# A graph kernel: counts before gates, bases in pieces, half of a tile's counts on ScalarE, and 17 blocks of a scatter moved to the first node stage

## The chip, the cores and the metric

The kernel runs on one core of one Trainium2 chip, whose engines work side by side: TensorE (PE; its weight loads are PEld), VectorE (DVE), ScalarE (ACT), GpSimd (POOL) and SyncE (SP). They share an on-chip memory of 128 partitions and wait for each other on semaphores. DMAs are issued by SP, ACT or POOL, each with a queue of its own, and moved by 16 DMA engines. The metric is the device time of one execution in microseconds (us); less is better.

## The reference

Four graph layers on 50000 nodes of 48 channels and 50000 edges (src, dst); after each layer comes the sum with x and a layer norm. Cut to what the change touches:

```python
# layer 0: sums over edges by dst
ci = rsqrt(max(out_deg, 1)); cj = rsqrt(max(in_deg, 1))
agg = segment_sum(x[src] * ci[src][:, None], dst) * cj[:, None]
h = where(in_deg[:, None] > 0, agg, x)
x = layernorm(x + relu(h @ W.T + b))
# layer 1: sums over edges by src, with a gate per edge
gate = silu(edge_attr @ W1.T + b1) @ W2.T + b2
gate = gate + adapt_logit(node_type[src], node_type[dst])
msg = gate * x[dst] * (cw(edge_weight) * node_vec[dst])[:, None]
x = layernorm(x + normed(x + segment_sum(msg, src) / tot))
```

Layer 2 sends messages by relation, layer 3 is a graph convolution with batch statistics. Neither is touched.

## The kernel before

Edges are brought into an order by window of their node, once by dst and once by src, so that each later sum is a product with a one-hot matrix. The ordering is the first stage (`sort_edges`). Edges lie as 128 partitions x 391 tiles (NT). A unit is 8 tiles (49 units), a half is four, a quarter 13 units. A key's window has a high part of 25 values (HI) and a low part of 16 (LO).

`sort_edges` has two rounds, r = 0 for dst and r = 1 for src:

- `hots_of` (VectorE, L566, L568) makes one-hots of both parts. `counts` (TensorE, L737; ScalarE copies, L852) multiplies them into counts by tile. `scan` (VectorE) reduces them (L574), waits for one small product (`sum_up`, L743), runs a prefix sum (L586) and writes the bases as a bf16 part (L591) and its rest (L593) into `ab`.
- `search` (TensorE) takes unit after unit: `turn` transposes the one-hots (L750, copied by ScalarE at L860), `look` multiplies them with the bases (L760), and `matched` compares all edges of a tile with each other (L768), which is 2 where the keys are equal. `ranks` (VectorE) counts with one operation per tile the equal ones of earlier lanes (L607), picks the base (L613, L618), and after each quarter turns ranks into row numbers (L624 to L629, semaphore `row_ready`).
- `gates` (TensorE L722, L728; ScalarE L839, L844; SP L495, L483) computes the edge gates, a call per unit, 50 in all: 8 calls ahead of the first counts, 6 ahead of the first search, one after every third unit of both searches, 3 ahead of the second.

After round 1, `hots` (VectorE, L674, L676), `degrees` (L807, L811), ScalarE's copy (L896), `types` (L820) and `picks` (L685) go over 98 groups of four tiles and give out-degrees and each edge's node type, in `extra`. Then the rows of table0 = (x * ci, 1) are built in 14 groups: load by ACT's queue (L906), product (L709), store (L915).

GpSimd does two scatters by indirect DMA, one DMA of 128 rows per tile: `pay` (4 words) into `sorted` (L528) as rows of round 0 become known, then gate and extra (52 words) into `sorted2` (L540). For the latter SP loads gate rows into one of 6 slots (L509) and ScalarE's `fill` adds the four words of `extra` (L890), in its order between the copies of L896. Each DMA group waits for the one three units earlier.

Next is the sum of layer 0 (`plain_edges`, GpSimd gathers at L1072), then `nodes0`, over 14 groups of 28 nodes per partition. VectorE: scaling (L2149), sum with the own rows (L2152), residual (L2159), mean and variance (L1933 to L1943), result (L1952). GpSimd copies x (L2120) and multiplies it by `alone` (L2124). SP first loads `rows2`, four words of each row of `sorted2` (L2091), then x (L2105). The following stage, `filter_edges`, needs `rows2` at once. Stages are parted by a barrier of all engines.

## Time and profile before

| | |
|---|---|
| median of 3 runs | 5260.48 us (5253.7 to 5261.01) |
| the profiled execution | 5253.95 us, its span 5252.2 us |
| busy: PE, DVE, POOL, ACT | 2995.6, 3431.1, 2726.9, 1056.4 us |
| sorting stage | to about 1289 us |
| sum of layer 0 | about 1298 to 1864 us |
| first node stage | 1864 to 2126 us |
| granted TensorE clock | mean 0.64 of full speed |

Times in the rows are in us from the start of the span, durations of one instruction in ns where a row says mean or min/median/max. Names with L are lines of the kernel before. A row by stretch gives its length, the busy us (and count) of PE, PEld, DVE, ACT and POOL, then the granted TensorE clock, the DMA engines' busy share and GB/s. What stands in brackets in an order of time is the idle time before the instruction and what ended it.

### The profile page before, as it was taken

How to read it: one execution, taken by the hardware profiler on the slowest of the kernel's cores; microseconds unless marked ns; L12 is line 12 of the kernel's file. 1: busy time of each engine (PE TensorE's matmuls, PEld its weight loads, DVE VectorE, ACT ScalarE, POOL GpSimd, SP SyncE). 2: the span in 40 equal slices, each digit the busy share in tenths (PEclk: the TensorE clock that was granted, in tenths of full speed). 3: DMA queues.
4: the chain of work that ended last, by engine and by line, in shares of the span. 5: the costliest groups of instructions: out<-in, count | busy, mean ns of one | idle time of the engine just before them, and what ended most of it. 6: DMA issues, size and time to landing. Idle time of an engine off the chain costs nothing. (4 is left out here: it accounts for less than half of the span.)

```text
span 5252.2 us, 60202 instructions
## 1 busy us (share of the span) xinstructions
PE 2995.6 (57%) x17781; PEld 2495.0 (48%) x17781; DVE 3431.1 (65%) x8950; ACT 1056.4 (20%) x2375; POOL 2726.9 (52%) x2445
## 2 busy tenths in 40 slices
PE   3877805541566644355554428888886636666700
PEld 2555502220466644355554425666665636666700
DVE  4787807773444448677779977777777864443489
ACT  2332201110000012000015554444441100000211
POOL 0288777776877722677730017775000047776224
PEclk9999956675555555555555557877885555555555
DMA  1110101115111152122112221111001321111113
GB/s 42 35 33 25 33 3 41 41 41 177 16 19 19 19 52 94 41 39 40 39 29 54 49 40 20 20 20 15 1 1 49 113 67 19 19 19 40 48 37 110
DMA packets 288926, 212.80 MB, mean 41 GB/s; under 512 B 212862, under 2 KB 257696, under 8 KB 288624
## 3 DMA queue, kind: packets, MB, share of 16 engines
q1 hardware_dynamic: 144784, 90.48, 7.2%
q0 software_dynamic: 75072, 50.40, 6.1%
q10 hardware_dynamic: 68768, 68.25, 3.9%
q8 instruction: 147, 2.41, 0.2%
q14 instruction: 155, 1.27, 0.1%
HBM read 129.41 MB, written 79.43 MB: 40 GB/s over the span
## 5 line engine op out<-in xcount | busy, mean ns | idle before, releaser
L1072 POOL DMA_INDIRECT last_rows<-tmp_table,keep_take x391 | 426.9, 1092 | 746.3 <-SPq L1178 627.4
L1072 POOL DMA_INDIRECT l_rows<-tmp_table,keep_take x391 | 399.7, 1022 | 564.0 <-POOLq L172 445.2
L528 POOL DMA_INDIRECT tmp_sorted<-sort_pay,sort_row x391 | 439.8, 1125 | 293.2 <-DVE sort_row L629 174.3
L1072 POOL DMA_INDIRECT l_rows<-tmp_table,l_take x391 | 432.5, 1106 | 149.4 <-issue 118.9
L1072 POOL DMA_INDIRECT gcn_rows<-tmp_table,keep_take x391 | 428.0, 1095 | 134.1 <-issue 118.9
L540 POOL DMA_INDIRECT tmp_sorted<-sort_cnt,sort_row x391 | 392.5, 1004 | 119.1 <-issue 119.1
L1093 DVE TENSOR_TENSOR l_acc<-l_acc,psum 128x49 f32 (+2 forms) x1222 | 267.7, 219 | 237.0 <-PE psum L1150 87.5
L685 DVE SCALAR_TENSOR_TENSOR sort_run<-psum,sort_early 128x392 f32<-128x392 f32 x391 | 196.8, 557 | 230.7 <-PE psum L820 230.7
L1150 PE MATMUL psum<-last_rows,last_hot_main 128*128 128x48 f32 x782 | 176.9, 413 | 225.6 <-ACTq L1084 150.1
L820 PE MATMUL psum<-sort_zw,sort_pohT 128*128 128x392 bf16 x391 | 123.3, 459 | 315.1 <-ACT sort_pohT L896 314.8
L1796 PE MATMUL psum<-l_rows,n_hot 128*128 x784 | 173.7, 414 | 203.3 <-DVE n_hot L1807 203.3
L1150 PE MATMUL psum<-gcn_rows,gcn_hot_main 128*128 128x49 f32 x782 | 176.9, 413 | 189.1 <-ACTq L1084 95.3
L1150 PEld LDWEIGHTS psum<-last_rows,last_hot_main 128*128 128x128 f32 x782 | 170.6, 330 | 231.8 <-issue 231.8
L1796 PEld LDWEIGHTS psum<-l_rows,n_hot 128*128 128x128 f32 x784 | 169.3, 331 | 207.7 <-issue 207.7
L1150 PEld LDWEIGHTS psum<-gcn_rows,gcn_hot_main 128*128 128x128 f32 x782 | 170.6, 330 | 196.0 <-issue 196.0
L1370 DVE TENSOR_REDUCE rel_best<-psum 128x96 f32<-128x768 f32 x196 | 186.2, 950 | 79.5 <-PE psum L1456 78.9
L607 DVE SCALAR_TENSOR_TENSOR sort_run<-psum,keep_before 128x128 f32<-128x128 f32 x782 | 172.3, 285 | 91.8 <-PE psum L768 91.8
L820 PEld LDWEIGHTS psum<-sort_zw,sort_pohT 128*128 128x128 bf16 x391 | 46.6, 131 | 382.3 <-ACT sort_pohT L896 344.4
L1105 DVE TENSOR_TENSOR last_hot_rest<-keep_rest_,keep_lane 128x1024 f32<-128x1024 f32 x49 | 60.0, 1225 | 251.7 <-PE psum L1169 251.7
L1528 PE MATMUL psum<-l_rows,n_hot 128*128 x784 | 173.7, 414 | 88.4 <-DVE n_hot L1549 88.4
L1105 DVE TENSOR_TENSOR gcn_hot_rest<-keep_rest_,keep_lane 128x1024 f32<-128x1024 f32 x49 | 60.0, 1226 | 247.4 <-PE psum L1169 247.4
L1150 PE MATMUL psum<-l_rows,rel_hot_main 128*128 128x48 f32 x782 | 161.6, 388 | 103.1 <-issue 98.4
(332 smaller groups left out, 9043.0 us busy)
## 6 DMA issues: line engine op xcount, KB each, us to landing
flt_gate<-tmp_sorted SPq DMA_DIRECT2D x48, 208.0 KB, 2.4
tmp_table<-n_row ACTq DMA_DIRECT2D x14, 700.0 KB, 3.3
n_x<-tmp_table SPq DMA_DIRECT2D x28, 350.0 KB, 3.2
tmp_table<-sort_hot ACTq DMA_DIRECT2D x14, 686.0 KB, 4.4
sort_hot<-in_x ACTq DMA_DIRECT2D x14, 672.0 KB, 6.8
n_x<-in_x SPq DMA_DIRECT2D x14, 672.0 KB, 4.6
tmp_table<-l_acc ACTq DMA_DIRECT2D x28, 336.0 KB, 5.1
n_x<-tmp_table SPq DMA_DIRECT2D x28, 336.0 KB, 3.0
```

Source lines behind the costliest of these rows:

```text
L528: nc.gpsimd.indirect_dma_start(out=d["sorted"], in_=pay[:, t, :], in_offset=None, out_offset=bass.IndirectOffsetOnAxis(ap=row[0][:, t:t + ...
L540: nc.gpsimd.indirect_dma_start(out=d["sorted2"], in_=load[k % SLOTS][:, i, :], in_offset=None, out_offset=bass.IndirectOffsetOnAxis(ap=row ...
L607: last = v.scalar_tensor_tensor(junk[:, i, :], ps[:, 4 + at % 2, (i - i0) * P:(i - i0 + 1) * P], 1.5, c["before"][:, :], ALU.is_gt, ALU.mu ...
L685: v.scalar_tensor_tensor(junkw[:, i, :], ps[:, 3 + (t0 + i) % 5, 0:NW], 1.0, woh[k % 3][:, i, :], ALU.mult, ALU.mult, accum_out=extra[:, t ...
L820: t.matmul(ps[:, 3 + (t0 + i) % 5, 0:NW], pohT[k % 2][:, i * P:(i + 1) * P], zw[:, :], start=True, stop=True).then_inc(z_looked, 1)
L1072: self.nc.gpsimd.indirect_dma_start(out=self.msgs[:, j * self.S:(j + 1) * self.S], out_offset=None, in_=table, in_offset=bass.IndirectOffs ...
L1093: self.nc.vector.tensor_tensor(to, to, part, ALU.add).then_inc(done, 1)
L1105: self.nc.vector.tensor_tensor(self.hot_rest[u % 2][:, 0:n, :], spread(self.o.rest[:, w0:w0 + n], P), along(self.c["lane"][:, :], n), ALU. ...
L1150: last = self.nc.tensor.matmul(PSUM_OF[self.nc][:, self.banks[u % 2], i * W:(i + 1) * W], self.hot_main[u % 2][:, i, :], self.msgs[:, (j0 ...
L1370: v.tensor_reduce(to[:, i0:i0 + n, :], ps[:, bank:bank + n, 0:NK].rearrange("p b (r j) -> p b j r", r=NR), AX, ALU.max).then_inc(chosen, 1)
L1528: last = nc.tensor.matmul(ps[:, h % 4, i * W:(i + 1) * W], hot[h % 2][:, i, :], msgs[:, bass.ds(at[i], W)], start=True, stop=True)
L1796: last = nc.tensor.matmul(ps[:, h % 4, i * W:(i + 1) * W], hot[h % 2][:, i, :], msgs[:, bass.ds(at[i], W)], start=True, stop=True)
```

## The change

- `QUARTERS` become `PIECES` of 48, 104, 120 and 119 tiles; rows become known by piece. The bases of a piece are written just before its units (`spread_bases`), in both rounds.
- On TensorE and ScalarE the first counts come before any gates. Ten calls of gates stand between them and the first search, eight ahead of the second search; none is left over.
- The second half of each unit is counted by ScalarE (`tally`): TensorE adds 2 * before - 3 by a product with the identity to the comparison, ScalarE takes Relu with a sum over the tile. The first half stays with VectorE.
- A row of gate in DRAM is 52 words. Gates are stored into its first 48, `extra` into the last four by SP (`store_extra`); the slots are loaded whole, and `fill` is gone.
- The rows of table0 have five buffers, loaded straight into the 49-word rows (`fetch`) and multiplied in place.
- Only 32 units (256 tiles) of the second scatter stay in the stage. 17 blocks (135 tiles, `LATE`) are scattered in `nodes0` by GpSimd, from rows and row numbers (`row2`) through DRAM. VectorE makes the product with `alone` there, x is not copied, and `rows2` is loaded at the end.

```diff
 CBANK = 32
-QUARTERS = ragged(NT, 13 * STEP)
+PIECES = [(0, 48), (48, 104), (152, 120), (272, NT - 272)]
 FOUR = 4
-
-
-def quarter_of(t):
-
-    return t // (13 * STEP)
+LATE = 17
+KEPT = (NU - LATE) * STEP
+
+
+def piece_of(t):
+
+    return sum(t >= t0 for t0, _ in PIECES) - 1
...
+        first, every = 10, 3
+        third = first + U // every
+        fourth = third + 8
+        soon = units[:U - LATE]
+        assert fourth + U // every == U + 1
...
                 sp.wait_ge(gate_copied, k + 1)
-                sp.dma_start(d["gate"].rearrange("(p t) c -> p (t c)", p=P)[:, t0 * D:(t0 + n) * D],
-                             gate[k % 2][:, 0:n * D]).then_inc(gate_stored[k % 2], 16)
+                sp.dma_start(d["gate"].rearrange("(p t) c -> p t c", p=P)[:, t0:t0 + n, 0:D],
+                             gate[k % 2][:, 0:n * D].rearrange("p (t c) -> p t c", c=D)).then_inc(gate_stored[k % 2], 16)
...
+            sp.wait_ge(cut_ready, 1)
+            sp.wait_ge(row_ready, 2 * len(PIECES))
+            sp.dma_start(d["row2"].rearrange("(p t) -> p t", p=P)[:, KEPT:NT], row[1][:, KEPT:NT].bitcast(F32)).then_inc(
...
+            def store_extra(k):
+                t0, n = soon[k]
+                sp.wait_ge(z_picked, t0 + n)
+                with nc.allow_non_contiguous_dma(reason="four words of each row of gate"):
+                    sp.dma_start(d["gate"].rearrange("(p t) c -> p t c", p=P)[:, t0:t0 + n, D:WS],
+                                 extra[:, t0:t0 + n, :]).then_inc(extra_stored[k % 2], 16)
+
+            def load_slot(k):
+                t0, n = soon[k]
+                sp.wait_ge(extra_stored[k % 2], 16 * (k // 2 + 1))
                 if k >= SLOTS:
                     sp.wait_ge(*landed(placed, k - SLOTS))
-                sp.dma_start(load[k % SLOTS][:, 0:n, 0:D],
-                             d["gate"].rearrange("(p t) c -> p t c", p=P)[:, t0:t0 + n, :]).then_inc(
+                sp.dma_start(load[k % SLOTS][:, 0:n, :].rearrange("p t c -> p (t c)"),
+                             d["gate"].rearrange("(p t) c -> p (t c)", p=P)[:, t0 * WS:(t0 + n) * WS]).then_inc(
...
+            store_extra(0)
+            for k in range(1, len(soon)):
+                store_extra(k)
+                load_slot(k - 1)
+            load_slot(len(soon) - 1)
...
+            hold(pool, row_ready, 2 * len(PIECES), pool_passed)
+            for k, (t0, n) in enumerate(soon):
                 if k >= 3:
...
-                st.did(v.tensor_copy(ab[:, :, 0:LO].rearrange("h t l -> h l t"), run[:, :, 0:NT]))
+                spread_bases(r, 0)
+
+            def spread_bases(r, q):
+                t0, n = PIECES[q]
+                cols = slice(t0, t0 + n)
+                st.did(v.tensor_copy(ab[:, cols, 0:LO].rearrange("h t l -> h l t"), run[:, :, cols]))
                 st.wait()
-                v.tensor_tensor(ab[:, :, LO:2 * LO].rearrange("h t l -> h l t"), run[:, :, 0:NT],
-                                ab[:, :, 0:LO].rearrange("h t l -> h l t"), ALU.subtract).then_inc(ab_ready, 1)
+                v.tensor_tensor(ab[:, cols, LO:2 * LO].rearrange("h t l -> h l t"), run[:, :, cols],
+                                ab[:, cols, 0:LO].rearrange("h t l -> h l t"), ALU.subtract).then_inc(ab_ready, 1)
...
+                    dve.wait_ge(ab_ready, r * len(PIECES) + piece_of(t0) + 1)
+                    i0, m = halves[k][0]
+                    dve.wait_ge(matched, r * half_at[U] + half_at[k] + 1)
+                    if k or r:
+                        dve.wait_ge(tallied, r * U + k)
+                    for i in range(i0, i0 + m):
+                        last = v.scalar_tensor_tensor(junk[:, i, :], ps[:, 4, (i - i0) * P:(i - i0 + 1) * P],
+                                                      1.5, c["before"][:, :], ALU.is_gt, ALU.mult,
+                                                      accum_out=within[:, t0 + i:t0 + i + 1])
+                    last.then_inc(tallied, 1)
...
+                        dve.wait_ge(counted_by_act, r * U + k + 1)
...
+                        if q + 1 < len(PIECES):
+                            spread_bases(r, q + 1)
+
+            v.tensor_scalar(below[:, :], c["before"][:, :], 2.0, -3.0, ALU.mult, ALU.add).then_inc(below_ready, 1)
...
+            for b in range(DEEP):
+                st.did(v.tensor_copy(rows[b][:, :, D], c["ones"][:, 0:GN]))
...
             for g in range(NGN):
-                b = g % 2
-                dve.wait_ge(x_loaded[b], 16 * (g // 2 + 1))
-                wait(dve, x_stored[b], 16 * (g // 2))
-                v.tensor_tensor(rows[b][:, :, 0:D], x[b][:, :, :], spread(ci[:, g * GN:(g + 1) * GN], D),
-                                ALU.mult).then_inc(row_built, 1)
+                b = g % DEEP
+                x = rows[b][:, :, 0:D]
+                dve.wait_ge(x_loaded[b], 16 * (g // DEEP + 1))
+                v.tensor_tensor(x, x, spread(ci[:, g * GN:(g + 1) * GN], D), ALU.mult).then_inc(row_built, 1)
...
+                    wait(pe, counted_by_act if h else tallied, r * U + k)
                     for i in range(i0, i0 + m):
                         one = hotT[b][:, i * P:(i + 1) * P]
-                        last = t.matmul(ps[:, 4 + at % 2, (i - i0) * P:(i - i0 + 1) * P], one, one, start=True,
-                                        stop=True)
+                        if h:
+                            t.matmul(ps[:, 5, (i - i0) * P:(i - i0 + 1) * P], c["identb"][:, :], below[:, :],
+                                     start=True, stop=False)
+                        last = t.matmul(ps[:, 4 + h, (i - i0) * P:(i - i0 + 1) * P], one, one, start=not h, stop=True)
...
-                pe.wait_ge(ab_ready, r + 1)
                 for k in range(U):
+                    pe.wait_ge(ab_ready, r * len(PIECES) + piece_of(units[k][0]) + 1)
...
+            counts(0)
+            sum_up(0)
             for k in range(first):
                 gates(k)
-            counts(0)
-            sum_up(0)
-            for k in range(first, first + second):
-                gates(k)
-            search(0, first + second)
+            search(0, first)
             counts(1)
             pe.wait_ge(ranked, U)
             sum_up(1)
             for k in range(third, fourth):
                 gates(k)
             search(1, fourth)
-            for k in range(fourth + U // every, U + 1):
-                gates(k)
 
...
+            def tally(r, k):
+
+                t0, _ = units[k]
+                i0, m = halves[k][1]
+                act.wait_ge(matched, r * half_at[U] + half_at[k + 1])
+                wait(act, counted_by_act, r * U + k)
+                for i in range(i0, i0 + m):
+                    last = a(junk2[:, i - i0, :], ps[:, 5, (i - i0) * P:(i - i0 + 1) * P], ACT.Relu,
+                             accum_out=within[:, t0 + i:t0 + i + 1])
+                last.then_inc(counted_by_act, 1)
...
+                    if k:
+                        tally(r, k - 1)
...
+                tally(r, U - 1)
...
-            for k in range(first):
...
             counts(0)
...
-            for k in range(first, first + second):
+            for k in range(first):
                 gates(k)
-            turns(0, first + second)
+            turns(0, first)
...
-            for k in range(fourth + U // every, U + 1):
-                gates(k)
-
-            def fill(k):
-
-                t0, n = units[k]
-                act.wait_ge(z_picked, t0 + n)
-                act.wait_ge(cut_ready, 1)
-                act.wait_ge(scanned, 2)
-                if k >= SLOTS:
-                    act.wait_ge(*landed(placed, k - SLOTS))
-                a(load[k % SLOTS][:, 0:n, D:WS], extra[:, t0:t0 + n, :], ACT.Copy).then_inc(slot_filled, 1)
-
...
+            def fetch(g):
+                wait(act, x_stored[g % DEEP], 16 * (g // DEEP))
+                with nc.allow_non_contiguous_dma(reason="rows one word wider than those of x"):
+                    act.dma_start(rows[g % DEEP][:, :, 0:D], d["x"][0:NODES].rearrange("(p w) c -> p w c", p=P)[
+                        :, g * GN:(g + 1) * GN, :]).then_inc(x_loaded[g % DEEP], 16)
+
+            act.wait_ge(matched, 2 * half_at[U])
+            act.wait_ge(ranked, 2 * U)
+            for g in range(DEEP):
+                fetch(g)
...
-                if k >= 3 and k % 2 == 1:
-                    fill((k - 3) // 2)
-            for k in range((K - 1 - 3) // 2 + 1, U):
-                fill(k)
-            act.wait_ge(matched, 2 * half_at[U])
-            act.wait_ge(ranked, 2 * U)
...
+            act.wait_ge(cut_ready, 1)
+            act.wait_ge(z_picked, NT)
+            with nc.allow_non_contiguous_dma(reason="four words of each row of gate"):
+                act.dma_start(d["gate"].rearrange("(p t) c -> p t c", p=P)[:, KEPT:NT, D:WS],
+                              extra[:, KEPT:NT, :]).then_inc(late_stored, 16)
             act.wait_ge(dm_ready, 1)
             a(root[:, :], dm[:, :], ACT.Sqrt).then_inc(rooted, 1)
...
+                              rows[g % DEEP][:, :, :].rearrange("p t c -> p (t c)")).then_inc(x_stored[g % DEEP], 16)
+                if g >= 2 and g - 2 + DEEP < NGN:
+                    fetch(g - 2 + DEEP)
...
-        kept = [s.sb(f"kept{b}", [P, GN, D]) for b in range(2)]
+        late = s.sb("late", [P, LATE, STEP, WS])
+        late_row = s.sb("late_row", [P, LATE * STEP], I32)
...
+        tiles = [min(STEP, NT - KEPT - u * STEP) for u in range(LATE)]
+
+        def landed(u):
+
+            return placed[u % 3], 16 * sum(n for i, n in enumerate(tiles[:u + 1]) if i % 3 == u % 3)
...
-            with nc.allow_non_contiguous_dma(reason="four words of each row of sorted2"):
-                sp.dma_start(rows2[:, :, :], d["sorted2"].rearrange("(p t) c -> p t c", p=P)[:, :, D:WS]).then_inc(
-                    rows_loaded, 16)
...
+            def late_unit(u):
+                n = tiles[u]
+                sp.dma_start(late[:, u, 0:n, :].rearrange("p t c -> p (t c)"), d["gate"].rearrange(
+                    "(p t) c -> p (t c)", p=P)[:, (KEPT + u * STEP) * WS:(KEPT + u * STEP + n) * WS]).then_inc(
+                    late_loaded[u], 16)
...
+            def own_rows(g):
+                hold(sp, prod.taken, 2 * (g - 1), sp_passed)
+                sp.dma_start(x[g % 2][:, :, :].rearrange("p t c -> p (t c)"), node_rows(d["x"], g, P, D)).then_inc(
+                    loaded[g % 2], 16)
+
+            own_rows(0)
+            sp.dma_start(late_row[:, 0:NT - KEPT].bitcast(F32), d["row2"].rearrange("(p t) -> p t", p=P)[:, KEPT:NT]).then_inc(
+                row_loaded, 16)
+            late_unit(0)
+            own_rows(1)
+            for u in range(1, LATE):
+                late_unit(u)
+            tail(0, 0, P)
+            for g in range(2, NGN):
+                own_rows(g)
+                tail((g - 1) // 2, (g - 1) % 2, P)
             tail(PAIRSN, 1, P)
+            for u in range(LATE - 3, LATE):
+                sp.wait_ge(*landed(u))
+            with nc.allow_non_contiguous_dma(reason="four words of each row of sorted2"):
+                sp.dma_start(rows2[:, :, :], d["sorted2"].rearrange("(p t) c -> p t c", p=P)[:, :, D:WS]).then_inc(
+                    rows_loaded, 16)
             sp.wait_ge(rows_loaded, 16)
...
-            def body(u, b, rows):
-                g = 2 * u + b
-                R = slice(0, rows)
-                hold(pool, loaded[b], 16 * (u + 1), pool_passed)
-                hold(pool, prod.taken, 2 * (g - 1), pool_passed)
-                nc.gpsimd.tensor_copy(kept[b][R, :, :], x[b][R, :, :]).then_inc(kept_ready, 1)
-                hold(pool, alone_ready, g + 1, pool_passed)
-                hold(pool, prod.x_ready, g, pool_passed)
-
-                nc.gpsimd.tensor_tensor(own[R, :, :], x[b][R, :, :], spread(alone[R, :], D),
-                                        ALU.mult).then_inc(owned, 1)
-            over_nodes(pool, body)
+            hold(pool, row_loaded, 16, pool_passed)
+            for u, n in enumerate(tiles):
+                hold(pool, late_loaded[u], 16, pool_passed)
+                if u >= 3:
+                    hold(pool, *landed(u - 3), pool_passed)
+                for i in range(n):
+                    nc.gpsimd.indirect_dma_start(
+                        out=d["sorted2"], in_=late[:, u, i, :], in_offset=None,
+                        out_offset=bass.IndirectOffsetOnAxis(ap=late_row[:, u * STEP + i:u * STEP + i + 1], axis=0),
+                    ).then_inc(placed[u % 3], 16)
...
+                wait(dve, loaded[b], 16 * (u + 1))
+                wait(dve, alone_ready, g + 1)
+                v.tensor_tensor(own[R, :, :], x[b][R, :, :], spread(alone[R, :], D), ALU.mult).then_inc(owned, 1)
...
-                wait(dve, kept_ready, g + 1)
                 for tiles, product in prod.results(dve, u, b, rows):
                     v.scalar_tensor_tensor(prod.by_bank(y[R, tiles, :]), product, 0.0,
-                                           prod.by_bank(kept[b][R, tiles, :]), ALU.max,
+                                           prod.by_bank(x[b][R, tiles, :]), ALU.max,
                                            ALU.add).then_inc(prod.taken, 1)
...
-                   sorted2=(P * NT, WS), gate=(P * NT, D))
+                   sorted2=(P * NT, WS), gate=(P * NT, WS), row2=(P * NT,))
...
```

## Rows read from the trace of the kernel before

**Rows 1.** Source lines L528 and L540, the scatters, and who waited for L540.

```profile
L528 POOL DMA_INDIRECT tmp_sorted<-sort_pay,sort_row x391: 965/969/27273, 218.5 to 776.2; - x196
...
L540 POOL DMA_INDIRECT tmp_sorted<-sort_cnt,sort_row x391: 965/969/2337, 777.5 to 1287.9; - x196
...
  ACT sort_cnt L890: 423.9, 43
```

**Rows 2.** TensorE in order of time, three calls of gates before the counts.

```profile
44.24 2.02 PE L722 MATMUL psum<-sort_early,keep_f 80*96 80x512 f32 x2 [15.18 <-POOL sort_early L520]
...
82.60 2.02 PE L722 MATMUL psum<-sort_early,keep_f 80*96 80x512 f32 x2 [3.46 <-DMA sort_early<-in_attr]
...
89.68 2.02 PE L722 MATMUL psum<-sort_early,keep_f 80*96 80x512 f32 x2 [3.40 <-DMA sort_early<-in_attr]
```

**Rows 3.** VectorE in order of time, reduction of the first counts.

```profile
108.12 6.66 DVE L574 TENSOR_REDUCE sort_tot<-sort_cnt 25x16 f32<-25x6256 f32 x1 [33.29 <-ACT sort_cnt L852]
```

**Rows 4.** TensorE in order of time, first search: unit, call of gates, fourth unit.

```profile
170.31 1.04 PE L750 MATMUL psum<-keep_identb,sort_hot 128*41 128x128 bf16 x8 [15.18 <-DVE sort_ab L593]
...
177.16 2.02 PE L722 MATMUL psum<-sort_early,keep_f 80*96 80x512 f32 x2
...
180.76 1.04 PE L750 MATMUL psum<-keep_identb,sort_hot 128*41 128x128 bf16 x8
```

**Rows 5.** Groups of ScalarE: form, count | busy us, mean ns | idle before.

```profile
L1886 ACT ACTIVATE l_acc<-l_acc,n_inv 128x48 f32<-128x48 f32 x784 | 180.0, 321 | 76.3 <-DVE n_inv L1843 76.3
```

**Rows 6.** All engines in order of time, second scan and bases beside the scatter.

```profile
374.08 13.21 DVE L586 TENSOR_TENSOR_SCAN sort_run<-sort_mask,sort_cnt 25x6272 f32<-25x6272 bf16 x1
374.85 26.37 POOL L528 DMA_INDIRECT tmp_sorted<-sort_pay,sort_row  x1 [0.30 <-issue]
387.32 13.79 DVE L591 CAST sort_ab<-sort_run 25x6256 bf16<-25x6256 f32 x1
401.15 27.31 DVE L593 TENSOR_TENSOR sort_ab<-sort_run,sort_ab 25x6256 bf16<-25x6256 f32 x1
401.53 27.27 POOL L528 DMA_INDIRECT tmp_sorted<-sort_pay,sort_row  x1 [0.30 <-issue]
```

**Rows 7.** VectorE in order of time, last rows of both rounds.

```profile
342.28 0.28 DVE L629 SCALAR_TENSOR_TENSOR sort_row<-sort_dst_over,sort_dst_f 128x79 int32<-128x79 int32 x1
...
600.48 0.24 DVE L629 SCALAR_TENSOR_TENSOR sort_row<-sort_dst_over,sort_dst_f 128x79 int32<-128x79 int32 x1
```

**Rows 8.** DMA packets of two stretches: 603 to 610, and 1865 to 1894.

```profile
DMA packets 6400, 1.19 MB, mean 170 GB/s; under 512 B 6400, under 2 KB 6400, under 8 KB 6400
...
DMA packets 49894, 0.81 MB, mean 28 GB/s; under 512 B 49894, under 2 KB 49894, under 8 KB 49894
```

**Rows 9.** Busy us (count), clock, DMA share, GB/s by stretch; ScalarE in order.

```profile
611.00:665.00 54.00, 29.96 (x169) 13.03 (x168) 54.00 (x230) 8.52 (x20) 41.20 (x43) 0.89 0.03 2
1225.00:1283.00 58.00, 0.00 (x0) 0.00 (x0) 21.48 (x14) 0.00 (x0) 46.73 (x38) 0.50 0.92 318
...
628.62 0.60 ACT L896 ACTIVATE sort_pohT<-psum 128x512 bf16<-128x512 bf16 x1 [3.24 <-PE psum L807]
...
643.98 0.60 ACT L896 ACTIVATE sort_pohT<-psum 128x512 bf16<-128x512 bf16 x1 [3.24 <-PE psum L807]
```

**Rows 10.** VectorE in order of time, end of the types.

```profile
1203.93 0.56 DVE L698 TENSOR_SCALAR sort_run<-psum 128x392 f32<-128x392 f32 x1
```

**Rows 11.** SP, GpSimd, VectorE in order of time, first node stage, next start.

```profile
1865.17 29.05 SPq L2105 DMA_DIRECT2D n_x<-in_x  x2
...
1897.89 1.30 POOL L2120 COPY n_kept<-n_x 128x1344 f32<-128x1344 f32 x1 [46.94 <-DMA n_x<-in_x]
...
1973.18 1.56 DVE L2149 TENSOR_TENSOR n_h<-l_acc,n_cj 128x1344 f32<-128x1344 f32 x1 [0.22 <-DVE n_cj L2146]
...
1988.74 1.56 DVE L2149 TENSOR_TENSOR n_h<-l_acc,n_cj 128x1344 f32<-128x1344 f32 x1 [0.23 <-DVE n_cj L2146]
...
2126.03 0.53 DVE L975 CAST l_take<-by_src_rows 128x391 int32<-128x391 f32 x1 [4.34 <-PEq L172]
```

100 lines of the change are left out of this document (34 added, 66 removed).

## The prediction

> **What bounds the kernel now.** I read the 40 slices and the waits first, then each engine's order of time over the first 1300 us, then the first node stage. GpSimd begins its 391 row scatters at 218.5 us and is never without work until 1289 us: each of the 2 x 391 indirect DMAs follows the last after 0.3 us of issue [rows 1]. An undisturbed one takes 0.97 us, so the pace is 1.27 us per tile, 498 us per scatter. The end of the sorting stage is therefore the start of the first scatter, two times 498, and what held GpSimd up. VectorE, TensorE and ScalarE are off this path once the first quarter of ranks is there; in the second scatter ScalarE waits for slots 423.9 us in all [rows 1]. So the change must be read twice: what it takes off GpSimd, and how early the rank and type chain, which had cover until now, can end. That chain becomes the bound, and my number hangs on it.
>
> **Start of the first scatter.** Before, eight calls of gates stand ahead of the counts on TensorE. They wait for their loads: from one to the next are 7.08 us, and the last one begins at 89.68 and takes 3.6, to 93.3 [rows 2, 4]. The first began at 44.2. VectorE is idle 33.29 us ahead of the reduction of the counts at 108.12 [rows 3]; it had nothing else from 74.8 us. With counts first this reduction starts at about 75 and ends at 81.6. Then ten calls of gates follow instead of six, before the search: eight took 49.0, two more 14.2, together 63.2. I add 5 for the gate stores, which become 1024 packets of 192 B instead of 128 of 1536 B (bounds 0 and 11: [rows 8] shows 6400 small packets in 7 us, so 1024 are at most 1.1 us, and they stand ahead of the next load). Search can begin at 81.7 + 63.2 + 5 = 150 instead of 170.3 [rows 4]; the scan and the first piece of bases (13.2 + 48/391 of 41.1 = 18 us) are done at 101 and hidden. The first rows are now due after 6 units, not 13. By [rows 4] three units and one call of gates take 10.45 us; two such triples with their longer pace (below), turn, copy and the four operations on the ranks give 150 + 28 = 178 for the first scatter, 40 us earlier than 218.5.
>
> **Pace of the search.** In it TensorE has no idle time: 10.45 us per three units [rows 4]. Four matmuls of identity by mask are added per unit. Eight of this size took 1.04, so 0.12 each, 0.5 per unit, 11.9 per triple. The four counts moved to ScalarE: its accumulating form is not in the trace. Nearest are 128x48 activations, 180.0 us for 784, 0.23 each [rows 5]; bounds 0.23 and 0.6 (twice 0.32, the length of one). I take 0.35, nearest to the row plus a read of the sum. A unit's second half on TensorE waits for ScalarE's four of the unit before: 4p + 1.2 us per unit, against TensorE's own 2.75. At 0.35 that is 2.6 and hides; I take 12.1 per triple. The halved tallies of VectorE gain nothing, for it waited on TensorE.
>
> **Bases by pieces.** One round's cast and subtraction cost 13.8 + 27.3 us and scale with columns [rows 6]. Pieces 2 to 4 are 343/391 of it, 36 us, and now interrupt the search, since TensorE waits for each. The same operations stop GpSimd: the indirect DMA issued at 374.85 lasts 26.37 us and the next 27.27, ending with the cast and with the subtraction [rows 6]. Cost on GpSimd: before 52 us (round two only), now 30 + 47 = 77, and I leave 5 for the one-hot builds. The skill speaks of this too. The Trainium skill, page "SBUF — State Buffer", section "Who interferes with whom", has casts take the pair of ports that GpSimd shares, but infers that a tensor_tensor does not stop descriptor generation. By that rule the second DMA would have lasted about 1 us; the row at 401.53 with the subtraction of 27.31 beside it disagrees, and I go by the row.
>
> **Sum along the rank and type chain.** First round: 150 + 2 + 16.3 triples x 12.1 (198) + 36 + 3 (three refills) = 389, before 342.6. Between this and the second sum of counts lie 31 us, unchanged (342.3 to just before the scan at 374.08 [rows 6, 7]). Eight calls of gates instead of three then stand ahead of the second search: 7 x 7.08 + 3.6 = 53, and 5 for the stores. Second search from 389 + 31 + 58 = 478; end 478 + 2 + 198 + 36 + 3 = 717, before 600.7 [rows 7]. So ranks end 116 us later. GpSimd doesn't feel it: its first scatter ends at 178 + 498 + 82 = 758. Then types and degrees: before the slots stopped them VectorE was busy 54.0 of 54 us, and a unit took 7.68 (four half units from 628.62 to 643.98) [rows 9]. The fills and the wait for slots are gone, so 49 units take 376 + 2. Ahead of them ScalarE issues five fetches of table0 in 192 B packets, 17920 in all. An issue waits for the transfers before it: SP's second load behind the 49894 small ones was held 29.05 us [rows 8, 11]. At that pace or at that of the 6400 in 7 us the five hold ScalarE 10 to 19 us, less some 4 before it is wanted; I take 10 (bounds 0 and 15). End at 1105 instead of 1204 [rows 10]. The stores and loads of `extra` are 16 B and 208 B rows on SP's queue; about 6 us for the first slot, ready at 717 + 19 + 6 = 742, hidden under the first scatter. GpSimd: 758 + 256 x 1.28 = 1086.
>
> **Rows of table0.** From 1204 to about 1287 before, in part a wait for ScalarE's last fills; then the DMA engines are 92% busy at 318 GB/s [rows 9], so a fetch or a store of some 690 kB takes 2.2 us. Five fetches now lie ahead, but each is 3584 packets of 192 B. Loads of such packets ran at 170 to 185 GB/s [rows 8], so a fetch is 3.7 us. Nine fetches 33, fourteen stores 31, the late 17280 four-word rows 10 (49894 took 29 us [rows 8]): 74, plus 1 to begin. End at 1105 + 75 = 1180; bounds 45 (transfers overlap) and 90. Before, the last scatter landed at 1289, so the sorting stage gains 109.
>
> **First node stage.** The load of rows2 kept SP for 29.05 us and the first rows of x came 28 us late [rows 11]. It moves behind the late scatter, where its 30 us are bare. At the front 28 us are saved. The product with `alone` costs VectorE 14 x 1.56, as L2149, since it moves from GpSimd; the period of a group is 15.56 [rows 11]. Without GpSimd's copy of 1.30 us beside them [rows 11] small operations of VectorE may get shorter; I take 0.8 per group, bounds 0 and 1.3. VectorE ends near the start + 240, before + 257. GpSimd: 135 late rows x 1.27 = 172, and five two-input operations of 1.56 per group. Between nothing and all of their time is lost; in the rows of table0 38 scatters took 58 us instead of 48 beside 14 of them [rows 9], so 0.7 each. I take 0.85, since here three stand back to back: 60 in all, with 6 for the first load start + 239. Then rows2: 239 + 5 + 30 + 4 = 278, before 261 (1865.2 to 2126.0 [rows 11]). Cost 17, bounds 0 and 60.
>
> **Sum.** -109 + 17 = -92 from the span of 5252.2: 5160, and 5162 by the execution's own time of 5253.95. The median of the runs is 6.5 above that execution, so 5168 there. I say **5165**.
>
> **Rivals.** (a) *GpSimd stays last in the stage*: table0's transfers overlap and the types keep up, the stage ends at 1086 + 6 of held-up scatters. For it: GpSimd ended both scatters before; against: DMA at 92%. -197 + 17 gives 5075; halfway, 5110. (b) *The late scatter is the bound of the node stage*: if each two-input operation stops GpSimd in full, as in [rows 6], 6 + 172 + 109 and 39 for rows2 give start + 326: +65 instead of +17, 5213. (c) *Slower than before, by ScalarE*: if one accumulating activation takes over 0.64 us, the unit takes 3.8 instead of 2.8, 48 us per round, which eats the 95; at 0.8 the time is 5320. It would need more than twice the length of the 128x48 row. (d) *Subtractions do not stop GpSimd*: its scatters end earlier everywhere, but it is not last in the sort; the node stage gives 12 back, 5153. The Trainium skill's "SBUF — State Buffer", "Who interferes with whom", is the page with this rule; no row is for it. (e) *The change doesn't do what it says*: the gates only move from ahead of the counts to behind them, and if the stores in packets of 192 B stretch a call from 7.08 to 12, the chain is 18 calls x 4.9 = 88 later: 5253.
>
> **How the numbers follow.** Forecast 0.50 (5130 to 5200), (a) 0.15, (b) 0.15, (c) 0.08, (d) 0.07, (e) 0.05. The range 5090 to 5240 leaves out (c), (e) and the far end of (a). What can be told from no change here is some 0.2%, 10 us. Faster by more: 0.88; within: 0.04 (most of (e)); slower: 0.08.
>
> **What would show it.** The first L528 scatter near 178; ten gate calls of 7 to 8 us from 82; triples of 12; L685's first pick near 721 and last near 1105; the first table0 row after it, and GpSimd idle from 1086 to the stage's end near 1180; in the node stage a first group about 5 us after its start, rows2 as the last transfer, the stage 278 long. The prediction is wrong if ranks end over 30 us from 717, if the last L709 and not a scatter isn't what ends the stage, or if GpSimd's 135 late scatters run past start + 260.

## The result and the profile after

| | before | changed |
|---|---|---|
| median of the runs, us | 5257.36 (5253.7 to 5261.01, 4 runs) | 5221.76 (5215.09 to 5222.59, 4 runs) |
| span of the profiled execution, us | 5252.2 | 5220.9 |
| ratio, 95% interval | | 0.993 (0.9912 to 0.9947) |

The change makes the kernel 36 us faster, where 92 were forecast. The range (5090 to 5240) held the time and the sign was right; the size was not, and the time lies above the 5130 to 5200 that I gave half the chance.

The changed kernel in order of time, TensorE and VectorE, where the forecast has its milestones (columns: start us, duration us, engine, line, operation, tiles):

```profile
81.77 2.02 PE L757 MATMUL psum<-sort_early,keep_f 80*96 80x512 f32 x2
...
145.77 2.02 PE L757 MATMUL psum<-sort_early,keep_f 80*96 80x512 f32 x2 [5.15 <-DMA sort_early<-in_attr]
154.49 2.02 PE L757 MATMUL psum<-sort_early,keep_f 80*96 80x512 f32 x2 [5.04 <-DMA sort_early<-in_attr]
...
433.26 0.28 DVE L661 SCALAR_TENSOR_TENSOR sort_row<-sort_dst_over,sort_dst_f 128x119 int32<-128x119 int32 x1
...
803.31 0.28 DVE L661 SCALAR_TENSOR_TENSOR sort_row<-sort_dst_over,sort_dst_f 128x119 int32<-128x119 int32 x1
...
1183.44 0.56 DVE L735 TENSOR_SCALAR sort_run<-psum 128x392 f32<-128x392 f32 x1
...
1265.39 0.24 SPq L1001 DMA_DIRECT2D l_acc<-tmp_starts  x1
```

These answer to [rows 7] (both ends of the ranks) and [rows 10]. The first three rows are the first, the ninth and the last of the ten lone calls of gates: ahead of the last two TensorE idles some 5 us for their loads, and from one to the other are 8.7 us, where [rows 2] has 7.08. Ranks(1) end at 803.6, 203 us later than before (600.7), where 116 were forecast. L1001 is the first load of the next stage; before, it stood at 1297.93. So the sorting stage gains 32.5 us, not 109.

GpSimd's two scatters by source line, and one unit of the first search on TensorE:

```profile
L556 POOL DMA_INDIRECT tmp_sorted<-sort_pay,sort_row x391: 954/958/14204, 187.5 to 771.2; - x196
```

```profile
836.16 0.96 POOL L566 DMA_INDIRECT tmp_sorted<-sort_cnt,sort_row  x1 [63.97 <-DMA sort_cnt<-tmp_gate]
...
1159.52 0.96 POOL L566 DMA_INDIRECT tmp_sorted<-sort_cnt,sort_row  x1 [0.30 <-issue]
```

```profile
244.47 1.04 PE L785 MATMUL psum<-keep_identb,sort_hot 128*41 128x128 bf16 x8
245.44 0.39 PE L795 MATMUL psum<-sort_ab,sort_hotT 25*128 25x32 bf16 x8
245.77 0.60 PE L805 MATMUL psum<-sort_hotT 41*128 41x128 bf16 x4
246.30 0.29 PE L803 MATMUL psum<-sort_early,keep_identb 128*128 128x128 bf16 x1
246.52 0.29 PE L805 MATMUL psum<-sort_hotT 41*128 41x128 bf16 x1
246.74 0.29 PE L803 MATMUL psum<-sort_early,keep_identb 128*128 128x128 bf16 x1
...
248.06 0.41 PE L785 MATMUL psum<-keep_identb,sort_hot 128*41 128x128 bf16 x2
```

GpSimd now idles 64 us between its scatters, since ranks(1) are not there, and is done at 1160.5 while types run to 1183.5: the chain of ranks and types sets the end, as forecast. The last block shows why it is long. Four count matmuls in a row need 0.53 us to the next instruction; then come four pairs of mask and count, from 246.30 to 248.06, 0.44 a pair. The unit is 3.59 us, and three of them with a call of gates take 14.38 where [rows 4] has 10.45 and the forecast 12.1. The clock has no part in it: the granted clock was 1.00 of full speed, the 2.4 GHz level, in both searches of both kernels.

The first node stage, SP and VectorE, answering to [rows 11]:

```profile
1831.83 0.33 SPq L2148 DMA_DIRECT2D n_x<-in_x  x1
...
2054.79 0.33 SPq L2136 DMA_DIRECT2D n_z<-in_z  x1
2055.17 0.43 SPq L2137 DMA_DIRECT2D n_mult<-in_mult  x1
2055.71 0.86 SPq L2166 DMA_DIRECT2D by_src_rows<-tmp_sorted  x1
...
2090.72 0.54 DVE L1010 CAST l_take<-by_src_rows 128x391 int32<-128x391 f32 x1 [23.75 <-PEq L172]
```

It is 258.9 us long, 2 less than before (1865.17 to 2126.03 [rows 11]). L2166 is the load of rows2. The last late scatter ended at 2037.6, yet SP issued this load only at 2055.71: it stood in SP's queue behind the last group's z and mult, which waited for a buffer.

### The profile page after: what moved, and what is told of

The parts are those of the page before. It is cut to its first block and busy times, and to the rows that moved or that the text cites. A ratio compares the mean times of both kernels' runs of the same rounds, so it can differ in the third digit from the quotient of the medians.

```text
span 5220.9 us, 60787 instructions
## 1 busy us (share of the span) xinstructions
PE 3086.3 (59%) x18171; PEld 2514.6 (48%) x18171; DVE 3364.1 (64%) x8200; ACT 1156.2 (22%) x3107; POOL 2708.7 (52%) x2417
## 3 DMA queue, kind: packets, MB, share of 16 engines
q8 instruction: 151, 2.47, 0.2%
## 5 line engine op out<-in xcount | busy, mean ns | idle before, releaser
L556 POOL DMA_INDIRECT tmp_sorted<-sort_pay,sort_row x391 | 460.2, 1177 | 267.8 <-DVE sort_row L661 149.2
L638 DVE SCALAR_TENSOR_TENSOR sort_early<-psum,keep_before 128x128 bf16<-128x128 f32 x392 | 91.0, 287 | 392.7 <-PE psum L805 392.7
L566 POOL DMA_INDIRECT tmp_sorted<-sort_cnt,sort_row x256 | 246.6, 963 | 141.7 <-issue 76.5
L1831 PEld LDWEIGHTS psum<-l_rows,n_hot 128*128 128x128 f32 x784 | 169.3, 331 | 207.3 <-issue 207.3
L1185 PEld LDWEIGHTS psum<-l_rows,rel_hot_main 128*128 128x128 f32 x782 | 161.3, 314 | 121.4 <-issue 121.4
L1563 PEld LDWEIGHTS psum<-l_rows,n_hot 128*128 128x128 f32 x784 | 169.3, 331 | 92.7 <-issue 92.7
```

The lines of the kernel that those rows point to most:

```text
L556: nc.gpsimd.indirect_dma_start(out=d["sorted"], in_=pay[:, t, :], in_offset=None, out_offset=bass.IndirectOffsetOnAxis(ap=row[0][:, t:t + ...
L566: nc.gpsimd.indirect_dma_start(out=d["sorted2"], in_=load[k % SLOTS][:, i, :], in_offset=None, out_offset=bass.IndirectOffsetOnAxis(ap=row ...
L638: last = v.scalar_tensor_tensor(junk[:, i, :], ps[:, 4, (i - i0) * P:(i - i0 + 1) * P], 1.5, c["before"][:, :], ALU.is_gt, ALU.mult, accum ...
L1185: last = self.nc.tensor.matmul(PSUM_OF[self.nc][:, self.banks[u % 2], i * W:(i + 1) * W], self.hot_main[u % 2][:, i, :], self.msgs[:, (j0 ...
L1563: last = nc.tensor.matmul(ps[:, h % 4, i * W:(i + 1) * W], hot[h % 2][:, i, :], msgs[:, bass.ds(at[i], W)], start=True, stop=True)
L1831: last = nc.tensor.matmul(ps[:, h % 4, i * W:(i + 1) * W], hot[h % 2][:, i, :], msgs[:, bass.ds(at[i], W)], start=True, stop=True)
```

## The experiments

Expectations stand as they were written before each run. Runs of one group share a chip; between groups the kernel before moved from 5249 to 5258, so groups are compared by ratios to it. That leaves some 10 us open, for single stages move too: experiment 5 has experiment 1's code in the sorting stage, and its next stage begins at 1149.88 instead of 1162.39. So 6 to 8 are also compared with 5, which ran on the same chip. Experiments 3, 8, 13 and 14 are one execution each.

**1. Counts back on VectorE.** All eight counts of a unit on VectorE, no mask matmuls, all else as changed.

```diff
-                        if h:
-                            t.matmul(ps[:, 5, (i - i0) * P:(i - i0 + 1) * P], c["identb"][:, :], below[:, :],
-                                     start=True, stop=False)
-                        last = t.matmul(ps[:, 4 + h, (i - i0) * P:(i - i0 + 1) * P], one, one, start=not h, stop=True)
+                        last = t.matmul(ps[:, 4 + at % 2, (i - i0) * P:(i - i0 + 1) * P], one, one, start=True,
+                                        stop=True)
...
-                    if k:
-                        tally(r, k - 1)
```

> The changed kernel with one part undone: all eight counts of a unit are again on VectorE, and TensorE has no matmuls of identity by mask. Theory A (TensorE's added matmuls are what the forecast mis-sized: a unit takes 3.59 us of it instead of 2.26, three units with a call of gates 14.3 instead of 10.45): both searches lose 16.3 x 3.85 = 63 us each, ranks end near 804 - 126 = 678, types near 1058, the sorting stage near 1140, GpSimd's 256 scatters near 1095; time 5222 - 126 = 5096 (5085 to 5115). Rival B (the end of the stage was set by GpSimd's second scatter, which ended 23 us before the types did, and by its slots): no more than some 30 us are gained, 5190. Rival C (VectorE with eight counts a unit, 2.48 us, and the pieces of bases beside them, becomes the bound of the search): triples of 12 or more, 5150.

Measured 5111.02, ratio 0.9718 (0.9702 to 0.9734). Triples (three units and a call of gates) are 10.45 again, the ranks of the two rounds end at 375.9 and 687.9, types at 1070. Theory A holds: this part of the change costs 111 us by itself. The ranks come 116 us earlier where 126 were expected, and from the end of the types to the next stage's first load are 92.4 us instead of 81.9, in code that this edit does not touch. VectorE, with 2.47 us a unit, is no bound (C falls).

**2 and 3. Mask matmuls in a row.** One of 512 columns ahead of the four counts, or four of 128:

```diff
+                    if h:
+                        t.matmul(ps[:, 5, 0:m * P], c["identb"][:, :],
+                                 below.unsqueeze(1).broadcast_to([P, m, P]), start=True, stop=False)
```

```diff
+                    if h:
+                        for i in range(m):
+                            t.matmul(ps[:, 5, i * P:(i + 1) * P], c["identb"][:, :], below[:, :], start=not i,
+                                     stop=False)
```

> The changed kernel, but the four matmuls of identity by mask of a unit are one of 512 columns ahead of the four of the counts. Theory A1 (an identity matmul and a count matmul in turn take 0.44 us a pair, where eight alike in a row take 0.12 each, so the turn about is what costs): the second half of a unit falls from 1.76 to 0.43 + 0.48, the unit from 3.59 to 2.75, both rounds by 42 us each, time 5222 - 83 = 5139 (5125 to 5155). Rival D (ScalarE's counts with sums and its copy set the pace, not TensorE): unchanged within 10 us, 5222. Rival E (all the cost is in 512 more columns, whatever the order): unchanged too.

> The changed kernel, the four matmuls of identity by mask of a unit in a row, then the four of the counts. If the turn about costs (A1), a row of four and a row of four take about 0.5 each and the unit 2.8 to 2.9, time 5140 to 5155. If each matmul with the 128x128 identity is slow by itself (0.29 us or more each), the unit stays above 3.3 and the time above 5190.

Measured 5162.2, ratio 0.9818 (0.9802 to 0.9835), and 5163.31. TensorE in order of time in the third:

```profile
239.00 0.60 PE L806 MATMUL psum<-sort_hotT 41*128 41x128 bf16 x4
239.53 0.61 PE L802 MATMUL psum<-sort_early,keep_identb 128*128 128x128 bf16 x4
240.08 0.61 PE L806 MATMUL psum<-sort_hotT 41*128 41x128 bf16 x4
240.61 2.02 PE L757 MATMUL psum<-sort_early,keep_f 80*96 80x512 f32 x2
```

The same eight matmuls take 1.08 us instead of 1.76, and a triple 12.34, the forecast's figure but for 0.24. D and E fall. The gain is 60 us rather than 83, and both times lie above their ranges. Four matmuls in a row cost 0.54 and not 0.43 to 0.48, which over both searches is some 16 of the 23; another 6 lie between types and next stage (88 us instead of 82).

**4. The same part alone on the kernel before.** Its diff is the reverse of the first.

> The kernel before with one part of the change alone: half of the counts on ScalarE, with the matmuls of identity by mask on TensorE. Theory A: triples of 14.3 instead of 10.45; GpSimd starts after 13 units, 4.3 x 3.85 = 17 us later, near 235, and stays the bound to the end of the stage; ranks(1) end near 727, still ahead of its second scatter at 794. Time 5257 + 17 = 5274 (5268 to 5290). If the whole 126 us came through, 5383; if the halved counts relieved a bound, under 5257.

Measured 5270.06, ratio 1.0024 (1.0013 to 1.0035): 12 us slower. GpSimd began at 234.6 and ended its second scatter at 1304.0, 15 later than before; ranks(1), 124 us later at 724.9, were covered by its first scatter (to 793.3). The cost that is nearly hidden in the kernel before is bare once GpSimd is relieved.

**5. Rows2 ahead of the last tail**, on top of experiment 1 (as 6 to 8):

```diff
-            tail(PAIRSN, 1, P)
             for u in range(LATE - 3, LATE):
                 sp.wait_ge(*landed(u))
...
+            tail(PAIRSN, 1, P)
```

> On top of the kernel with all tallies on VectorE (5111): in the first node stage SP issues the load of rows2 as soon as the last late scatter has landed, ahead of the last group's z and mult instead of behind them. In the profile of the changed kernel this load was issued at 2055.7, 18 us after the last late scatter (2037.6), because SP waited for a buffer of that last pair of loads, and landed at 2090.5, 24 us after VectorE's last product. Theory N (the tail of the node stage is this load alone, and its issue is late by SP's order): issue near 1941, landing near 1976, the last pair of loads some 30 us behind it, last row near 1975: the stage 14 us shorter, 5097 (5093 to 5101). Rival: the last pair, held up by rows2, makes VectorE as late as the load was: 5108 or more.

```profile
1923.48 0.86 SPq L2147 DMA_DIRECT2D by_src_rows<-tmp_sorted  x1
1938.54 17.18 SPq L2118 DMA_DIRECT2D n_z<-in_z  x1
1955.77 0.43 SPq L2119 DMA_DIRECT2D n_mult<-in_mult  x1
1964.51 0.25 SPq L983 DMA_DIRECT2D l_acc<-tmp_starts  x1
```

Measured 5080.07, ratio 0.9681 (0.9661 to 0.9701). The load leaves 2 us after the last scatter (1921.3) and the stage is 9 us shorter (249 against 258); the z behind it is held 17.18 us, which probably takes back the 5 that are missing from the expected 14. By the ratios experiment 5 is 19 us under 1, more than its stage gained; the rest lies in the sorting stage, which this edit does not touch, and is the difference of two groups.

**6. Eight calls of gates ahead of the counts.**

```diff
+            for k in range(8):
+                gates(k)
             counts(0)
             sum_up(0)
-            for k in range(first):
+            for k in range(8, first):
                 gates(k)
```

> On top of the kernel with all tallies on VectorE (5111): eight of the first ten calls of gates stand ahead of the counts again, two behind. Theory O (in the changed order TensorE idles between calls that wait for their loads, 7.6 us each, from 82 to 158, while from 44 to 51 and in the reduction it has nothing; counts first does not bring the search forward, pieces of bases do): counts end at 107, reduction 108 to 115, scan to 129, first piece to 134, two calls to 130: search from 134 instead of 160, first scatter 157, everything after it in the sorting stage 26 us earlier: 5085 (5080 to 5095). Rival (as the forecast had it: the eight calls ahead are what delayed the search): search no earlier, 5111 or more.

Measured 5081.41, ratio 0.968 (0.9661 to 0.9699), some 20 us under experiment 1. Turns began at 135.0, but the bases only let the first pick end at 146.6, 15.7 us earlier than in 5 on the same chip (162.3). Ranks(1) gain 14.7 (666.4 against 681.1) and the next stage's start 14.1 (1135.75 against 1149.88); the other 6 are the difference of the groups. So counts ahead of gates costs some 14 us in this kernel. Theory O is right in sign; I had left out the 6.7 us of the reduction.

**7. Bases whole ahead of the search.**

```diff
-                spread_bases(r, 0)
+                for q in range(len(PIECES)):
+                    spread_bases(r, q)
...
-                        if q + 1 < len(PIECES):
-                            spread_bases(r, q + 1)
```

> On top of the kernel with all tallies on VectorE (5111): all four pieces of the bases of a round are made ahead of its search, none within it. Ten calls of gates (to 160) and eight in the second round (to 475) stand ahead of the searches, and the whole of the bases would be ready at 137 and near 425. Theory P (since the gates stand there, pieces cost and give nothing: 36 us in each round come off): ranks end near 688 - 75 = 613, types near 995; GpSimd becomes the bound of the stage, 765 + 256 x 1.27 = 1091, stage end near 1100 instead of 1163: 5047 (5040 to 5065). Rival (the bases are on the way to the search's start and pieces pay): first scatter later than 183 by up to 36 us, time 5111 to 5130.

Measured 5016.85, ratio 0.9557 (0.9533 to 0.9582): 85 us under experiment 1. Ranks end at 597.4 against 681.1 in 5. Beside 5, on the same chip, the next stage begins 77 us earlier (1072.42 against 1149.88). Theory P holds and gave too little: the time is 23 us under its range. GpSimd's first scatter was held up less (it lasts 552.7 us instead of 582.6 in 5), so its second ended at 1063.6 and not at 1091, together with the last product for the rows of table0 (1064.4).

**8. Three late blocks.**

```diff
-LATE = 17
+LATE = 3
```

> On top of the kernel with all tallies on VectorE (5111): 3 blocks of the second scatter instead of 17 are left to the first node stage. GpSimd has 368 scatters from 765.3, to 1233 and its landings, and ends the sorting stage at about 1236 instead of 1163; the node stage is not shorter, if its end is rows2 behind the last tail (23 late scatters end long before). Time 5111 + 70 = 5181 (5170 to 5190). Rival (late scatters lengthen the node stage through VectorE or the load of rows2 by tens of us): some of the 70 comes back there, under 5165.

Measured 5180.28 beside 5249.25 for the kernel before in this group, 0.987. GpSimd ended at 1236.9 and the next stage began at 1244.12. The node stage, with 23 late scatters, took 257.9 us (1809.65 to 2067.51), as long as in experiment 1 with 135 (257.9). So the late blocks bring 1.5% or some 80 us by the ratio to experiment 1, and 94 by the next stage's start beside 5 on the same chip (1244.12 against 1149.88), more than the 70 expected, and cost the node stage nothing.

**9. Experiments 5 and 7 together.**

> The two single edits that gained most, together: all tallies on VectorE, bases whole ahead of each search, and the load of rows2 ahead of the last pair of loads. The first alone gave 0.9557 of the time before, the second shortened the node stage from 257.9 to 248.9 us. If they add (they lie in different stages): 0.9540 of the time before, some 5008 beside 5249 (4998 to 5015). If the node stage gained nothing by it: as the run with whole bases.

Measured 5008.9, ratio 0.9537 (0.9521 to 0.9552). They add.

**10. Bases by single units, gates behind every second unit**, on top of 1 and 5.

```diff
-        first, every = 10, 3
+        first, every = 2, 2
...
+                    if k + 2 < U:
+                        spread_bases(r, k + 2)
```

> On top of all tallies on VectorE and the early load of rows2: bases are made one unit at a time, two units ahead of the search, and a call of gates stands behind each second unit (24 in a round) so that none but two is left alone on TensorE. Theory (the search was started late by gates that wait for loads, and interrupted by bases that VectorE could make in its idle time): search from near 101, a pair of units with a call takes 2 x 2.26 + 3.6 = 8.1, ranks(0) end near 303, ranks(1) near 555, types near 930; GpSimd starts near 130 and is the bound: 130 + 553 + 332 = 1015 where it was 1064 with whole bases. About 45 us under the run with whole bases and rows2: 4963 (4950 to 4985). Rival 1: small casts and subtractions hold GpSimd up more often than large ones, its first scatter takes 600: 5010. Rival 2: a call of gates cannot be had in 8 us because its load is issued a call ahead, the pair takes 10 us and ranks(1) end near 650: GpSimd is still the bound, no change in the end.

```profile
204.50 1.02 POOL L556 DMA_INDIRECT tmp_sorted<-sort_pay,sort_row  x1 [0.31 <-issue]
204.97 0.42 DVE L624 CAST sort_ab<-sort_run 25x128 bf16<-25x128 f32 x1
205.43 0.71 DVE L626 TENSOR_TENSOR sort_ab<-sort_run,sort_ab 25x128 bf16<-25x128 f32 x1
205.82 0.96 POOL L556 DMA_INDIRECT tmp_sorted<-sort_pay,sort_row  x1 [0.30 <-issue]
```

Measured 4977.78, ratio 0.9474 (0.9458 to 0.9489), the fastest: 5.3% under the kernel before. First scatter at 123.3, ranks end at 310.6 and 570.2. Its first scatter takes 516 us from end to end, not 552 as in 9: rival 1 falls, and the small operations hardly hold GpSimd up at all. GpSimd is done at 965.5. What ends the stage is the chain again, types to 950.9 and then the rows of table0 to the next stage at 1035.37, a bound that the expected 4963 had left out. How the gain divides between the smaller bases and the moved gates was not tested.

**11. The changed kernel with bases whole** (the edit of 7, ScalarE's counts kept).

> The changed kernel as it is (half of the tallies on ScalarE), only the bases whole ahead of each search. If pieces cost the chain some 80 us there as they did with all tallies on VectorE: ranks end near 724 instead of 804, and since the rank and type chain is what ends the stage, all of it comes through: 5222 - 80 = 5142 (5130 to 5155). If the pieces' 36 us a round were hidden behind TensorE's longer units: within 15 us of 5222.

Measured 5132.81, ratio 0.9768 (0.9752 to 0.9784), 85 us by the ratios: pieces cost the same in the kernel that was predicted. Ranks(1) end at 720.6.

**12. Pieces alone on the kernel before.**

```diff
-QUARTERS = ragged(NT, 13 * STEP)
+PIECES = [(0, 48), (48, 104), (152, 120), (272, NT - 272)]
...
+                        if q + 1 < len(PIECES):
+                            spread_bases(r, q + 1)
```

> The kernel before with the pieces alone (ranks and bases by 48, 104, 120 and 119 tiles). First scatter after 6 units of a search that starts at 154: near 180 instead of 218.5. GpSimd is the bound of this stage, so without hindrance 38 us come off: 5219. If casts and subtractions of the pieces stop GpSimd as the forecast said, those of round one, 36 us, now fall beside its scatters and take most back: some 8 us off, 5249 (5240 to 5257).

Measured 5232.87, ratio 0.9962 (0.9948 to 0.9976). The first scatter starts at 176.8, 42 us earlier, but lasts 584 instead of 558.7; GpSimd's second ends 15 us earlier (1274.1). The median is 20 us down; the 5 beyond GpSimd's 15 lie in later stages, which the edit does not touch. Where GpSimd is the bound, pieces pay some 15 us, between the two ends.

**13 and 14. Why do pairs cost?** Experiments 1 to 3 show that they do. Two causes were left: the stationary goes from 128 rows to 41 and back, or a matmul adds to the columns just written. One run gives the counts 128 rows, the other keeps 41 rows and moves the mask matmul two tiles on:

```diff
-                        one = hotT[b][:, i * P:(i + 1) * P]
+                        one = (hotT_full if h else hotT)[b][:, i * P:(i + 1) * P]
```

```diff
+                            j = (i - i0 + 2) % m
+                            last = t.matmul(ps[:, 5, j * P:(j + 1) * P], c["identb"][:, :], below[:, :],
+                                            start=False, stop=i == i0 + m - 1)
```

> The changed kernel with one difference: the turned one-hots lie in a tile of 128 partitions, the added ones zero, and ScalarE's four count matmuls of a unit take all 128 rows as stationary and moving, as the mask matmuls do, in the same order, pair by pair. Theory K (TensorE pays when it goes from a stationary of 128 rows to one of 41 and back): without that going back and forth the second half of a unit takes some 1.08 instead of 1.76 and the unit 2.91, three with a call of gates 12.3; time 5162 as with the masks in a row. Theory S (it pays where a matmul adds to columns that the one just before it wrote): unchanged, 3.59 and 14.38, 5222.

> The changed kernel, but in ScalarE's half of a unit the mask matmul that follows a count matmul writes the columns of the tile two further on, so that mask and count matmuls still take turns and none adds to the columns of the one just before it. Theory K (128 rows and 41 rows in turn cost): unchanged, 3.59 a unit, 14.38 for three, 5222. Theory S (adding to the columns just written costs): unit 2.9, 5162.

Measured 5144.52 and 5214.36. TensorE in order of time, first the counts with 128 rows, then the pairs on other columns:

```profile
231.21 0.31 PE L808 MATMUL psum<-sort_hotT 128*128 128x128 bf16 x1
231.31 0.31 PE L806 MATMUL psum<-sort_early,keep_identb 128*128 128x128 bf16 x1
231.42 0.31 PE L808 MATMUL psum<-sort_hotT 128*128 128x128 bf16 x1
231.53 0.31 PE L806 MATMUL psum<-sort_early,keep_identb 128*128 128x128 bf16 x1
...
234.65 0.31 PE L808 MATMUL psum<-sort_hotT 128*128 128x128 bf16 x1
234.89 1.04 PE L788 MATMUL psum<-keep_identb,sort_hot 128*41 128x128 bf16 x8
...
237.44 0.31 PE L808 MATMUL psum<-sort_hotT 128*128 128x128 bf16 x1
237.55 1.97 PE L760 MATMUL psum<-sort_early,keep_f 80*96 80x512 f32 x2
```

```profile
244.90 0.29 PE L806 MATMUL psum<-sort_early,keep_identb 128*128 128x128 bf16 x1
245.12 0.29 PE L802 MATMUL psum<-sort_hotT 41*128 41x128 bf16 x1
245.34 0.29 PE L806 MATMUL psum<-sort_early,keep_identb 128*128 128x128 bf16 x1
245.56 0.29 PE L802 MATMUL psum<-sort_hotT 41*128 41x128 bf16 x1
```

Theory K: from one matmul to the next 0.11 us with 128 rows throughout, in the same pairs on the same columns, and 0.22 when 128 and 41 rows take turns, whatever the columns. Theory K holds and S falls. The few us of the second run come from one change less per unit (its first count joins the four before): a unit is 3.48 instead of 3.59. The first run is 17 us under its expected 5162, since a unit has one change less than with the masks in a row, 2.80 us against 2.91. The last four rows of the first run narrow the rule down. From a stationary of 128 rows to one of 80 (the gates) are 0.11 us, no more than between like ones; in experiment 3, where four matmuls of 41 rows stand ahead, the gates begin 0.53 us after the first of them (240.08 to 240.61), 0.1 more than four times 0.11. So not every change of the row count costs, and where the limit lies between 41 and 80 rows was not tested. The transposes (128 rows by 41 columns) come 0.24 us after a matmul of 128 rows by 128; whether their columns or the transposing cost that is open. The Trainium skill, page "TensorEngine Tiling (Array Packing)", section "Tiling Modes", says that a change of the tiling mode drains TensorE. If stationaries of 41 and of 128 rows count as two modes, which no row here names, these rows agree and give its price, 0.11 us a change. I did not weigh this rule in the prediction; it spoke against the change.

## Why the prediction missed the size

| step | forecast | measured | adds to the time |
|---|---|---|---|
| search(0) starts | 150 | 158.1 | +8 |
| search(0) lasts | 239 | 275.4 | +36 |
| ranks(0) to search(1) | 89 | 96.3 | +7 |
| search(1) lasts | 239 | 273.7 | +35 |
| ranks(1) to end of types | 388 | 379.9 | -8 |
| types to next stage's first load | 84 (75 + the 9 of before) | 81.9 | -2 |
| first node stage | 278 | 258.9 | -19 |

The sum is +57 us; the rest of the span is 3 to 4 longer than before. The forecast span of 5160 becomes 5221.

**The step that failed** is "Pace of the search": "Four matmuls of identity by mask are added per unit. Eight of this size took 1.04, so 0.12 each, 0.5 per unit". They cost 1.33 (3.59 against the 2.26 from one unit to the next in the kernel before). Of it the four masks are 0.45, about as priced; eight changes between 128 and 41 rows at 0.11 (experiments 13 and 14) are the other 0.9, a term that the sum did not have. Over 16.3 triples a round, 2.28 us more each make 37, the two large entries. The row used for the price was one of eight like matmuls in a row; the change puts unlike ones in turn. Had the masks stood in a row the time would have been 5162 (experiments 2 and 3), beside the 5165 forecast, though in part because the errors of the gates and of the node stage nearly cancel.

**ScalarE's counts** were priced at 0.35 and go at 0.25 each, operation and read of the sum; in the first search TensorE waits for ScalarE once, 0.3 us, and for one of its copies. Rival (c) was the right danger, a longer unit, on the wrong engine.

**Gates.** The ten lone calls took 76.3 us where 68.2 were forecast (63.2 and 5 for the stores), and the eight between the rounds 64.7 for 58. From one lone call to the next are 8.7 us instead of 7.08. Rival (e) had this mechanism at 12 a call; it is there at a third of that, and that the stores in small packets cause it was not tested. The credit given to counts ahead of gates was wrong in kind: what brought the search forward was the first piece of bases (on the kernel before it alone brings the first scatter 42 us forward, experiment 12), and the order by itself loses some 14 us (experiment 6).

**Pieces** were priced rightly at 36 a round (4.3 and 8.5 us for the largest piece, [rows 6] by columns). What I did not see is that with ten and eight lone calls of gates ahead, whole bases would have been ready first and the 36 were spent for nothing. TensorE waited 39.7 us for pieces in the first search, and both rounds together cost 85 us (experiment 11) or 77 to 85 (experiment 7), once the ranks are the bound.

**GpSimd** was right: first scatter 187.5 for 178, end 772.2 for 758, held up by scan, cast and subtraction as by [rows 6]. After's rows show it again:

```profile
265.43 8.48 DVE L625 TENSOR_TENSOR sort_ab<-sort_run,sort_ab 25x1920 bf16<-25x1920 f32 x1
```

```profile
266.05 8.21 POOL L556 DMA_INDIRECT tmp_sorted<-sort_pay,sort_row  x1 [0.30 <-issue]
```

So rival (d) falls for large subtractions. Rival (a) had no chance with ranks at 804.

**Types.** The five fetches cost what was forecast:

```profile
802.56 14.54 ACTq L928 DMA_DIRECT2D sort_hot<-in_x  x4
817.14 0.60 ACT L939 ACTIVATE sort_pohT<-psum 128x512 bf16<-128x512 bf16 x1 [14.67 <-issue]
818.34 0.57 DVE L720 SCALAR_TENSOR_TENSOR sort_run<-psum,sort_early 128x392 f32<-128x392 f32 x1 [11.19 <-PE psum L853]
```

Issuing them held ScalarE 14.5 us, and the first pick came 14.7 us after the ranks instead of 5.6 before, 9 lost for the 10 forecast. That the stretch still came out 8 shorter is the pace of the units behind it: 365 us for 49, 7.5 each, not 7.68. **Rows of table0** took 82 for 84; since the same code took 86 and 92 in experiments 5 and 1, so close a hit is partly luck. **Node stage:** VectorE was done 235 us after the start (240 forecast). The late scatters took 1.18 us on the mean instead of 0.96, 30 us held up and not 60, and ended at start + 206, so rival (b) falls. The rows2 load came last and bare as said, 35 us with its landing for the 39 forecast; but its place was set by SP's order, not by the scatters, at start + 224 instead of 239. These two make the 19 us by which the stage came out shorter.

## What to carry to other kernels

Price an added instruction by a row in which it has the same neighbours: matmuls with 128 and 41 rows in turn cost twice what they cost in a row, and ordering them by kind, or filling the smaller up with zeros, gives it back. When a change relieves the bound (here 80 to 90 us by the late blocks), count again everything else that it adds to the next chain: parts that cost 12 us or gain 15 while GpSimd is the bound cost 111 and some 80 when ranks are. Work cut in pieces pays only if it was late; with something else waiting ahead of it anyway, do it whole, or do it in pieces so small that the idle time of its engine takes them.
